# The output bias of nine blocks moves from TensorE to GpSimd and VectorE

**Trace summary.** How to read it: one execution, slowest core, us unless ns; L and a number is a source line. 1 busy time by engine, 2 the same in 40 slices (tenths; PEclk the granted TensorE clock), 3 DMA queues, 4 the chain that set the end, 5 groups by cost and what they waited for, 6 DMA issues and landing times.

```text
span 201.5 us, 2982 instructions; the slowest of 8 cores (201.2 to 201.5 us)
## 1 busy us (share of the span) xinstructions
PE 193.7 (96%) x1100; PEld 155.4 (77%) x1100; DVE 166.4 (83%) x222; ACT 162.0 (80%) x223; POOL 1.4 (1%) x9
## 2 busy tenths in 40 slices
PE   7788899999999999999999999999999999999994
PEld 3377768788888888888888889878788787878883
DVE  5999988988899779987989565787888889797870
ACT  4999989977777788868988368588989898898861
POOL 2000000000000000000000000000000000000000
PEclk9999999999999999999999999999999999999999
DMA  3999999999999999999999999559999999999833
GB/s 102 294 325 325 316 344 330 315 353 326 356 329 325 323 322 338 333 340 324 327 335 338 319 332 344 188 198 287 309 378 299 345 333 290 390 251 386 268 118 130
DMA packets 17207, 61.38 MB, mean 305 GB/s; under 512 B 2172, under 2 KB 2831, under 8 KB 16936
## 3 DMA queue, kind: packets, MB, share of 16 engines
q1 hardware_dynamic: 17022, 61.03, 91.7%
q10 hardware_dynamic: 170, 0.15, 0.3%
HBM read 54.70 MB, written 6.48 MB: 304 GB/s over the span
## 4 chain that ended last, share of the span: by engine, by line
PE 86%; DVE 9%; issue 1%; DMA 1%; ACT 0%; DVEq 0%
PE psum L792 44%; PE psum L934 12%; PE psum L938 11%; PE psum L935 11%; DVE lo_word L601 4%; DVE hi_word L591 3%; PE psum L917 2%; PE psum L781 2%; DVE lo_word L617 2%; DMA raw_ids<-ids 1%; PE psum L816 1%; PE psum L898 0%; PE psum L894 0%; PE psum L895 0%; PE psum L878 0%
## 5 line engine op out<-in xcount | busy, mean ns | idle before, releaser
L635 DVE TENSOR_TENSOR low<-raw,high 128x1024 fp32r<-128x1024 f32 (+1 forms) x87 | 104.7, 1206 | 7.8 <-ACT high L420 7.0
L420 ACT ACTIVATE high<-raw 128x1024 fp32r<-128x1024 f32 (+1 forms) x87 | 91.0, 1047 | 21.6 <-PE psum L792 13.8
L792 PE MATMUL psum<-high,weight 128*128 128x512 f32 x196 | 53.0, 391 | 0.2 <-DVE weight L622 0.2
L792 PE MATMUL psum<-low,weight 128*128 128x512 f32 x196 | 52.7, 389 | 0.0
L792 PEld LDWEIGHTS psum<-high,weight 128*128 128x128 f32 x196 | 36.5, 188 | 8.1 <-ACT counts L389 0.7
L792 PEld LDWEIGHTS psum<-low,weight 128*128 128x128 f32 x196 | 36.8, 188 | 7.7
L934 PE MATMUL psum<-high,weight 128*128 128x512 f32 (+1 forms) x100 | 39.2, 392 | 0.0
L938 PE MATMUL psum<-high,weight 128*128 128x512 f32 (+1 forms) x100 | 38.5, 385 | 0.0
L935 PE MATMUL psum<-low,weight 128*128 128x512 f32 (+1 forms) x100 | 38.5, 385 | 0.0
L934 PEld LDWEIGHTS psum<-high,weight 128*128 128x128 f32 x100 | 18.8, 188 | 5.0 <-issue 1.4
L938 PEld LDWEIGHTS psum<-high,weight 128*128 128x128 f32 x100 | 18.8, 188 | 3.9
(11 more groups left out here) (89 smaller groups left out, 99.5 us busy)
## 6 DMA issues: line engine op xcount, KB each, us to landing
raw<-emb SPq DMA_DIRECT2D x49, 512.0 KB, 15.7
raw<-w_proj SPq DMA_DIRECT2D x36, 512.0 KB, 16.2
raw_extra<-w_proj SPq DMA_DIRECT2D x12, 512.0 KB, 14.4
logits<-stage SPq DMA_DIRECT2D x9, 512.0 KB, 13.2
wgate_sb<-w_gate SPq DMA_DIRECT2D x1, 2048.0 KB, 20.2
wrec_sb<-w_rec SPq DMA_DIRECT2D x1, 1024.0 KB, 23.9
logits<-wgate_sb SPq DMA_DIRECT2D x2, 512.0 KB, 12.7
logits<-stage SPq DMA_DIRECT2D x2, 256.0 KB, 2.5
```

The lines of the kernel that those rows point to most:

```text
L420: nc.scalar.activation(high[:, u % PARTS, 0:width(u)], raw_of(u)[:, 0:width(u)], ACT.Copy).then_inc(high_ready, 1)
L635: nc.vector.tensor_tensor(low[:, u % PARTS, 0:width(u)], raw_of(u)[:, 0:width(u)], high[:, u % PARTS, 0:width(u)].bitcast(F32), ALU.subtract)\
L792: last = nc.tensor.matmul(to, weight[:, u % PARTS, t, which, :], part[:, u % PARTS, t * HID:(t + 1) * HID], start=tile == 0 and part is hi ...
```

**Old kernel.**

| what | value |
|---|---|
| median of 3 runs | 203.74 us |
| the profiled execution's own time | 203.35 us |
| its span on the slowest core | 201.5 us |
| TensorE busy | 193.7 us (96%) |
| VectorE busy | 166.4 us (83%) |
| ScalarE busy | 162.0 us (80%) |
| GpSimd busy | 1.4 us (1%) |
| output stage, 176 to 188 us: TensorE / VectorE / ScalarE busy | 12.00 / 10.29 / 10.57 us |
| same stretch: DMA share, rate | 0.98, 311 GB/s |
| 188 to 201.5 us: TensorE / VectorE / ScalarE busy | 10.52 / 6.66 / 7.32 us |
| the last store, 106 KB, from issue to landing | 1.9 us |

**Task.**

```python
mask = (sequence_ids != 0)[..., None]                       # 1024 x 200 ids
seq_emb = jnp.where(mask, item_embeddings[jnp.clip(sequence_ids - 1, 0)], 0.0)
pooled = seq_emb.sum(axis=1) / jnp.maximum(mask.sum(axis=1), 1)
user_rep = pooled @ W_rec.T + b_rec                         # hidden 512
retrieved = item_embeddings[retrieved_indices].mean(axis=1) # 1024 x 50 ids
gate = jax.nn.sigmoid(jnp.concatenate([user_rep, retrieved], axis=1) @ gate_W.T + gate_b)
fused = gate * user_rep + (1.0 - gate) * retrieved
return fused @ proj_W.T + proj_b                            # 12500 items, all f32
```

**Patch.** Blocks 0 to 15 get their bias as before, in four groups on TensorE. For blocks 16 to 24 the first product starts the sum in PSUM. ScalarE copies blocks 16 to 23 to the stage as before, GpSimd then adds the bias there in place, and the store waits for GpSimd. VectorE adds the bias of block 24 as it takes the block out of PSUM. The bias of the nine blocks comes from DRAM already spread over all 128 partitions: 4308 f32 columns, 2.2 MB per core, loaded into the weights' tiles that are no longer needed and one new tile. The stores of the last three blocks are issued from ScalarE's queue in place of SyncE's.

```diff
+SUM_BLOCKS = 9
+FIRST_SUM = NBLK - SUM_BLOCKS
+WIDE_BEFORE, MORE_WIDE_BEFORE = E_UNITS + 16, E_UNITS + 34
...
+        wide_bias = [wrec_sb[:, i, :] for i in range(KT)] + [wgate_sb[:, KT + i, :] for i in range(KT)] + [wide_last]
...
             def store(first, blocks):
                 s = first // 2 % STAGE
-                sp.wait_ge(block_taken, first + blocks)
+                if first < FIRST_SUM:
+                    sp.wait_ge(block_taken, first + blocks)
+                else:
+                    sp.wait_ge(block_summed, first + blocks - FIRST_SUM)
...
+            def load_wide():
+
+                sp.wait_ge(wrec_low_ready, 2)
+                sp.dma_start(wrec_sb[:, :, :].rearrange("p k n -> p (k n)"), b_wide[:, 0:KT * HID])\
+                    .then_inc(wide_loaded, 16)
+                sp.dma_start(wide_last[:, :], b_wide[:, 2 * KT * HID:]).then_inc(last_wide_loaded, 16)
+
+            def load_more_wide():
+
+                sp.wait_ge(gate_done, KT)
+                sp.dma_start(wgate_sb[:, KT:2 * KT, :].rearrange("p k n -> p (k n)"),
+                             b_wide[:, KT * HID:2 * KT * HID]).then_inc(more_wide_loaded, 16)
...
-            for n in range(LAST_SINGLES, NBLK):
-                store(n, 1)
...
+            def sum_block(n):
+                s, half = n // 2 % STAGE, n % 2
+                pool.wait_ge(block_taken, n + 1)
+                if n == FIRST_SUM:
+                    pool.wait_ge(wide_loaded, 16)
+                elif n == FIRST_SUM + KT:
+                    pool.wait_ge(more_wide_loaded, 16)
+                block = staged[s][:, half * NCOL:(half + 1) * NCOL]
+                nc.gpsimd.tensor_tensor(block, block, wide_bias[n - FIRST_SUM], ALU.add).then_inc(block_summed, 1)
+
+            for n in range(FIRST_SUM, NBLK - 1):
+                sum_block(n)
...
+            def store_last(n):
+                s, half, cols = n // 2 % STAGE, n % 2, block_cols(n)
+                if n == NBLK - 1:
+                    act.wait_ge(last_summed, 1)
+                else:
+                    act.wait_ge(block_summed, n + 1 - FIRST_SUM)
+                act.dma_start(out[:, n * NCOL:n * NCOL + cols],
+                              staged[s][:, half * NCOL:half * NCOL + cols]).then_inc(stored[s], 16)
...
-                take_logits(n)
+                if n < NBLK - 1:
+                    take_logits(n)
+
+            for n in range(LAST_SINGLES, NBLK):
+                store_last(n)
...
+            def sum_last():
+                s, cols = (NBLK - 1) // 2 % STAGE, LAST_COLS
+                dve.wait_ge(unit_used, UNITS)
+                dve.wait_ge(last_wide_loaded, 16)
+                dve.wait_ge(stored[s], 16 * ((NBLK - 1) // 2 // STAGE))
+                nc.vector.tensor_tensor(staged[s][:, 0:cols], logits[(NBLK - 1) % 8][:, 0:cols], wide_last[:, :],
+                                        ALU.add).then_inc(last_summed, 1)
...
-                if n % QUARTERS == QUARTERS // 2 and n + QUARTERS // 2 < NBLK - 1:
+                if n % QUARTERS == QUARTERS // 2 and n + QUARTERS // 2 < FIRST_SUM:
                     add_bias(n + QUARTERS // 2)
+                if n >= FIRST_SUM:
+                    pe.wait_ge(block_taken, n - len(logits) + 1)
...
-                    nc.tensor.matmul(to, mix_high[:, k, :], w_high, start=False, stop=False)
+                    nc.tensor.matmul(to, mix_high[:, k, :], w_high, start=k == 0 and n >= FIRST_SUM, stop=False)
```

More of the change, by code:

```diff
@@ L57 @@
 LAST_COLS = ITEMS - (NBLK - 1) * NCOL
-BIAS_P, BIAS_N = NBLK, NCOL
+SUM_BLOCKS = 9
+FIRST_SUM = NBLK - SUM_BLOCKS
+BIAS_P, BIAS_N = FIRST_SUM, NCOL
 QUARTERS = 4
 QUARTER = P // QUARTERS
-BIAS_COLS = NBLK // QUARTERS * NCOL + LAST_COLS
+BIAS_COLS = FIRST_SUM // QUARTERS * NCOL
 E_UNITS = HI // 2
@@ L98 @@
 STORE_BEFORE = {E_UNITS + 32 + 4 * p: p for p in range(4)}
-assert NBLK % QUARTERS == 1 and ROWS == P and TILE_IDS <= P and HI % 2 == 0 and TAIL < PARTS
+WIDE_BEFORE, MORE_WIDE_BEFORE = E_UNITS + 16, E_UNITS + 34
+assert FIRST_SUM % QUARTERS == 0 and FIRST_SUM % 2 == 0 and ROWS == P and TILE_IDS <= P and HI % 2 == 0 and TAIL < PARTS
 assert SEQ < RETR_WEIGHT and TOPK < RETR_WEIGHT
@@ L104 @@
          + (3 * 4 + 4 * 2) * 2 * ROWS + 2 * HI * ROWS)
-SPARE = EARLY - 4 * (EXTRA * 2 * HID + 7 * 2 * NCOL + 2 * HID + 5 * KT * ROWS) - 2 * (BIAS_COLS + 3 * BIAS_N) - 4 * (KT * ROWS + HID)
+SPARE = EARLY - 4 * (EXTRA * 2 * HID + 7 * 2 * NCOL + 2 * HID + 5 * KT * ROWS) - 2 * (BIAS_COLS + 3 * BIAS_N) - 4 * (KT * ROWS + HID + LAST_COLS)
 def group_tables(g):
@@ L144, in load_order, with build @@
     return units[:GATE_AFTER + 1] + ["gate"] + units[GATE_AFTER + 1:]
-def build(nc, ids, emb, w_rec, b_rec, w_gate, b_gate, w_proj, b_proj, out):
+def build(nc, ids, emb, w_rec, b_rec, w_gate, b_gate, w_proj, b_proj, b_wide, out):
     bias_dram = nc.dram_tensor("bias_dram", (3, BIAS_P * BIAS_N), BF16, kind="Internal").ap()
@@ L211, in build @@
             user_row = sb("user_row", [P, HID], F32, later)
+            wide_last = sb("wide_last", [P, LAST_COLS], F32, later)
             retr_t = sb("retr_t", [P, KT, ROWS], F32, later)
@@ L318, in build @@
         block_taken = sem("block_taken")
+        wide_loaded = sem("wide_loaded")
+        more_wide_loaded = sem("more_wide_loaded")
+        last_wide_loaded = sem("last_wide_loaded")
+        block_summed = sem("block_summed")
+        last_summed = sem("last_summed")
         block = ctx.enter_context(nc.Block())
@@ L349, in _ @@
                 else:
+                    if step == WIDE_BEFORE:
+                        load_wide()
+                    if step == MORE_WIDE_BEFORE:
+                        load_more_wide()
                     if step in STORE_BEFORE:
@@ L448, in load_bias @@
                 act.wait_ge(bias_stored, 16)
-                whole = bias_dram[:, 0:(NBLK - 1) * NCOL].rearrange("j (n c) -> j n c", c=NCOL)
+                whole = bias_dram.rearrange("j (n c) -> j n c", c=NCOL)
                 for r in range(QUARTERS):
-                    act.dma_start(bias_row[QUARTER * r:QUARTER * r + 3, 0:NBLK // QUARTERS * NCOL],
+                    act.dma_start(bias_row[QUARTER * r:QUARTER * r + 3, :],
                                   whole[:, r::QUARTERS, :]).then_inc(bias_loaded, 16)
-                act.dma_start(bias_row[0:3, NBLK // QUARTERS * NCOL:], bias_dram[:, (NBLK - 1) * NCOL:ITEMS])\
-                    .then_inc(bias_loaded, 16)
             def mix_top(o):
@@ L762, in _ @@
                 split_low(u)
+            sum_last()
         @block.tensor
@@ L807, in add_bias @@
             def add_bias(first):
-                for n in range(first, NBLK if first + QUARTERS == NBLK - 1 else first + QUARTERS):
+                for n in range(first, first + QUARTERS):
                     if n >= len(logits):
@@ L919, in _ @@
                 last.then_inc(gate_done, 1)
-            pe.wait_ge(bias_loaded, 16 * (QUARTERS + 1))
+            pe.wait_ge(bias_loaded, 16 * QUARTERS)
             add_bias(0)
             for n in range(NBLK):
-                if n % QUARTERS == QUARTERS // 2 and n + QUARTERS // 2 < NBLK - 1:
+                if n % QUARTERS == QUARTERS // 2 and n + QUARTERS // 2 < FIRST_SUM:
                     add_bias(n + QUARTERS // 2)
+                if n >= FIRST_SUM:
+                    pe.wait_ge(block_taken, n - len(logits) + 1)
                 cols, to = block_cols(n), logits[n % 8][:, 0:block_cols(n)]
@@ L972 @@
     b_proj = np.zeros((BIAS_P, BIAS_N), x["L0_rec_proj_b"].dtype)
-    b_proj.reshape(-1)[:ITEMS] = x["L0_rec_proj_b"]
+    b_proj.reshape(-1)[:] = x["L0_rec_proj_b"][:FIRST_SUM * NCOL]
+    b_wide = np.ascontiguousarray(np.broadcast_to(x["L0_rec_proj_b"][FIRST_SUM * NCOL:], (P, ITEMS - FIRST_SUM * NCOL)))
     shared = {
@@ L977 @@
         "b_gate": np.ascontiguousarray(x["L0_rec_gate_b"].reshape(KT, P).T), "w_proj": w_proj,
-        "b_proj": b_proj,
+        "b_proj": b_proj, "b_wide": b_wide,
     }
```

**Outcome.** Change in run time: +2.6%.

The change makes the kernel slower: 208.98 us, median of 5 runs, against 203.63 us before; the ratio is 1.026, with a 95% interval from 1.024 to 1.029. A core's span runs from its first to its last instruction. The longest span of the profiled execution is 206.1 us (201.5 before), and the time beyond the longest span, 1.85 us in the profiled execution before, is 2.8 us in the median of these runs.

A forecast was written before the change was run, and what follows sets the result against it. The prediction took TensorE to set the output stage's pace: 203.74 - 1.1 (bias groups) + 3.4 (stall) + 0.5 (end) = 206.5 us, within 202.8 to 208.5; chance of slower 0.58.

The forecast's parts named there:

- The gain on TensorE: Output stage: two bias groups fewer on TensorE, 0.60 us in all for each, so TensorE done about 1.1 us earlier.
- The stall: Some seven adds beside VectorE's splits cost 4.2 to 8.4 us; less 1.5 and 1.4 given back, say 3.4.
- The mechanism: GpSimd's add and VectorE's split, each reading two SBUF operands, hold each other up; judged likelier than not.
- price per add: GpSimd's add of 512 elements beside a split: 0.6 us at VectorE's rate, or twice that, 1.2 us.
- The loads: The 2.2 MB of extra loads come some 28 us ahead of need and should hide; no cost in the sum.
- The loss at the end: Kernel's end: GpSimd's add follows block 23's copy, and the last store is issued behind block 23's: about 0.5 us lost.

**Why the prediction was right in its direction and wrong in its size.**

The prediction was a loss to 206.5 us, and the kernel took 208.98. The main cause of the 5.35 us that it lost is that the change runs into two limits at once, either of which makes most of the loss by itself. GpSimd's adds hold up VectorE's splits (the subtractions that make the low parts of the weights), so that TensorE's last product starts at 200.35 us in place of 196.92. And the 2.2 MB of extra loads keep the DMA engines full to the end: with the adds left out they are full to 200 us, and the last store lands 8.1 us after its issue, where it is 4.5 with the loads left out as well. With the adds and the two large loads both taken out the kernel took 205.23 us; with the adds alone put back 208.36, 3.1 more; with the loads alone put back 208.84, 3.6 more; with both, 208.98, 3.75 more. The other 1.6 us, from the 203.62 of the kernel before to 205.23, come from neither. When the large input was not handed over either, 0.5 us of them was left by the medians (203.88 against 203.37, on another chip); what the large input does there was not found.

- **The gain on TensorE, put at 1.1 us, was 1.3.** With the adds left out the last product starts at 196.92 us in place of 198.25. The size was right, but the sum took it as time saved, and none of it was: even without adds and large loads, with a small input and the stores as before, the kernel tied with the old one (203.40 against 203.31 us). The last store then landed after 2.8 us in place of 1.9, and the time beyond the longest span (from a core's first to its last instruction) was 2.6 us in place of 1.8.
- **The stall, put at 3.4 us as the middle of 1.3 to 5.5, was 3.4.** That is the last product's start with the adds (200.35 us) and without them (196.92). The mechanism was forecast, as likelier than not; that the middle of so wide a range came out is luck, as its price per add, 0.6 to 1.2 us, had no row behind it. One split of each block took 2.31 us in place of 1.23, and an add up to 2.22 us in place of the 1.27 that it took alone, more than the dearer price; each add cost VectorE 0.9 us in all. The Trainium skill, "SBUF — State Buffer", section Who interferes with whom, says that a VectorE instruction with two SBUF inputs contends with a GpSimd instruction that reads SBUF, and that the order of issue decides which of them blocks; the trace agrees with its 1.08 us more in one split of two, and fills by GpSimd that only wrote left the splits at 1.23.
- **The loads, said to come some 28 us ahead of need and so to hide, did not hide: the first step that failed.** Being early for their readers is not the question: they took DMA time that the stores at the end then lacked. At 323 GB/s, 2.2 MB are 6.8 us of it, an estimate. Before, the DMA engines had a gap from 130 to 140 us (share 0.69) and were under half busy from 190 us, on the core that was profiled; after, the first is full (1.01) and the end is full to 195 us. With the loads alone the last store landed 8.1 us after its issue, and the kernel was 5.2 us slower although TensorE was done 1.3 us earlier. Beside the adds they weigh little: with the adds kept and the two large loads taken out the time was only 0.6 us lower, within the spread of the runs, so this step is the smaller part of the miss.
- **The loss at the end, put at 0.5 us, was 2.5: the second step that failed, and the larger.** From the last product's start to the end of the span it went from 3.3 to 5.7 us. Later issue behind block 23's add is 0.4 of it, close to the forecast (1.1 us after the last product's start in place of 0.7). The slower landing, 4.1 us in place of 1.9, is nearly all the rest, and was not in the sum at all. Of these 2.2 us the large loads are 0.6: with them taken out and the adds kept the last store still landed after 3.5 us. Why it landed later than before even then was not found.
- **About 1 us more lies beyond the longest span** (2.8 us in the median, 1.85 in the profiled execution before), and the sum had no term for it. It was 1.8 to 3.6 us over the versions of the changed program, and 1.75 to 1.84 in the old program with the large input handed over unread; moving the last stores back to SyncE did not remove it. The traces show one thing there. In each version of the changed program some cores move a packet of 0.02 MB on the queue that is marked instruction, after their last instruction; in the kernel before, and with the unread input, no core does. Where the last such packet started 2.1 to 2.3 us after the longest span, in four profiled executions, the time beyond it was 3.3 to 3.6 us; at 1.6 and 1.5 us after, it was 2.5 and 2.2; at 0.3, 1.9. So the time beyond the span goes with a late load of instructions. No run moved that load by itself, so that it is the cause is not shown.

Of span alone the account closes: 3.4 for the stall, less 1.3 for the bias groups, plus 2.5 at the end is 4.6, and the span grew from 201.5 to 206.1 us. But the terms are not worth their size each, as the sum took them: taking out the adds, and the stall with them, gave back 0.1 us. The last store was then issued at 197.6 us in place of 201.4, but waited for the DMA queue and landed at 205.7 in place of 205.5.

**What to carry to other kernels.**

An engine that idles is not by that free for an extra add: here each add on the idle GpSimd cost VectorE 0.9 us. Before giving GpSimd work that reads SBUF, look for two-input instructions on VectorE in the same stretch. Extra loads are to be counted against the DMA time that is left in the whole run, not by how early their readers need them; here, in a queue that was full, they came out again as stores that landed 8.1 us after their issue. And when two costs act in parallel, undo each alone and both together: a run that undoes one of them gave back 0.1 or 0.6 us here, and would have acquitted it, while both together were 3.75. The kernel without both is then the one to compare with; it need not be the kernel before, and here was 1.6 us slower.

**What the runs showed that was not expected.**

With the large input the changed program's loads ran at 323 GB/s per core (mean of the eight, 5 to 100 us), from the start and with the same instructions there, against 328 in the kernel before, in the kernel before with that input unread, and in the changed program with a small one. With adds and large loads left out, the large input went with a later landing of the last store (4.5 against 2.7 us) and a longer span (202.8 against 200.9 us) than the small one. The cause was not found.
